# Small matrix products on two or on all four 64x64 tiles of TensorE, with half of the state copied across partitions

### What is the reference?

```python
def moore_penrose_pinv(a, iters=6):
    z = swapaxes(a, -1, -2) / init_scale
    for _ in range(iters):
        az = a @ z
        z = 0.25 * z @ (13.0 * I - az @ (15.0 * I - az @ (7.0 * I - az)))
    return z
...
attn2_inv = moore_penrose_pinv(attn2)
out = attn1 @ attn2_inv @ (attn3 @ v)
```

### Which lines change?

The first quarter of each unit is computed as before, on the tiles whose input and output partitions are the same. The second quarter's products go crosswise: input from one half of the partitions, output to the other. `four_tiles` orders a unit's products so that all four tiles take turns. What the second quarter's results meet on VectorE has to lie in the partitions of the output, so VectorE copies its state to the other half (`sx`). The second quarter's `dt` then sits in crossed partitions, as `s2` does, and its second product comes home. `et` of that quarter is formed in two halves. The moving operands of the products go from 96 to 80 columns, those of `z_w` to 16. TensorE waits for both quarters of a unit at once, and signals them from its last four products.

```diff
-        st = sb("st", [P, 2, PU, WIDE])
-        dt = sb("dt", [P, 2, PU, WIDE])
+        st = sb("st", [P, 2, PU, SG])
+        sx = sb("sx", [P, 2, PAIRS, SG])
+        dt = sb("dt", [P, 2, PU, SG])
...
+        def four_tiles(un):
+            for i in range(PAIRS):
+                for half in range(2):
+                    for hh in range(2):
+                        yield 2 * un + half, half * PAIRS + i, i, head_rows[hh], head_rows[hh ^ half]
...
+                def tiles(un, out_cols, lhs, rhs, done):
+                    for n, (q, slot, i, r, c) in enumerate(four_tiles(un)):
+                        ins = eng.matmul(ps_p[q][c, out_cols(i)], lhs(r, slot), rhs(r, slot), start=True, stop=True,
+                                         skip_group_check=True)
+                        if n in (4 * PAIRS - 3, 4 * PAIRS - 1):
+                            ins.then_inc(done, 1)
...
-                    for q in range(4):
-                        apart(eng, s_z, (s_it, (n - 1) * 4 + q + 1))
-                        product(st, st, q, s_m1)
-                        if q % 2 == 1:
-                            between(q // 2)
-                    for q in range(4):
-                        apart(eng, s_z, (s_e, (n - 1) * 4 + q + 1))
-                        product(s2, dt, q, s_m2)
-                        if q % 2 == 1:
-                            between(2 + q // 2)
+                    for un in range(2):
+                        apart(eng, s_z, (s_it, (n - 1) * 4 + 2 * un + 2))
+                        tiles(un, lambda i: slice(i * WIDE, i * WIDE + SG), lambda r, m: st[r, un, m, 0:LM],
+                              lambda r, m: st[r, un, m, :], s_m1)
+                        between(un)
+                    for un in range(2):
+                        apart(eng, s_z, (s_e, (n - 1) * 4 + 2 * un + 2))
+                        tiles(un, lambda i: slice(i * WIDE, i * WIDE + SG), lambda r, m: s2[r, un, m, :],
+                              lambda r, m: dt[r, un, m, :], s_m2)
+                        between(2 + un)
...
+                        crossed = q % 2 == 1
+                        if crossed:
+                            eng.wait_ge(s_it, (n - 1) * 4 + q + 1)
+                            for hh in range(2):
+                                eng.tensor_copy(sx[head_rows[1 - hh], un, :, :], st[head_rows[hh], un, pr, :])\
+                                   .then_inc(s_sx[un], 1)
                         nth(eng, s_s2, n - 1, 4, q)
-                        eng.scalar_tensor_tensor(dt[:, un, pr, r], st[:, un, pr, r], 3.0, src[:, :, r], ALU.mult, ALU.add)
-                        eng.scalar_tensor_tensor(dt[:, un, pr, w], st[:, un, pr, w], 4.0, src[:, :, w], ALU.mult, ALU.add)
-                        eng.tensor_tensor(et[:, un, pr, :], src[:, :, w], st[:, un, pr, w], ALU.add).then_inc(s_e, 1)
+                        if crossed:
+                            eng.wait_ge(s_sx[un], n * CROSSING)
+                        own = sx[:, un, :, :] if crossed else st[:, un, pr, :]
+                        eng.scalar_tensor_tensor(dt[:, un, pr, r], own[:, :, r], 3.0, src[:, :, r], ALU.mult, ALU.add)
+                        eng.scalar_tensor_tensor(dt[:, un, pr, w], own[:, :, w], 4.0, src[:, :, w], ALU.mult, ALU.add)
+                        if not crossed:
+                            ins = eng.tensor_tensor(et[:, un, pr, :], src[:, :, w], st[:, un, pr, w], ALU.add)
+                        else:
+                            for hh in range(2):
+                                home, c = head_rows[hh], head_rows[1 - hh]
+                                ins = eng.tensor_tensor(et[home, un, pr, :], src[c, :, w], st[home, un, pr, w], ALU.add)
+                        ins.then_inc(s_e, 1)
```

More of the change, by code:

```diff
@@ L1008, in build @@
         s_it = sem("state_ready")
+        s_sx = sems("state_crossed", 2)
         s_m1 = sem("first_product")
@@ L1044, in build @@
         GROUPS = NU // 2
+        CROSSING = 2
         SLOTS = 4 * ITERS
@@ L1105, in _ @@
             def _(eng):
-                def begin(g, first=False):
[L1107 to L1137, removed]
@@ new lines, in begin, with begin_s0 @@
+                def begin(g, first=False):
+                    for un in range(2):
+                        if first:
+                            apart(eng, s_z, (s_ab[un], g + 1))
+                        else:
+                            apart(eng, s_z, (s_ab[un], g + 1), (s_wb[un], g))
+                        tiles(un, lambda i: slice(i * LM, (i + 1) * LM), lambda r, n: a_cur[r, un, n, :],
+                              lambda r, n: ident2[r, :], s_at)
+                def begin_s0(g, units=range(2)):
+                    for un in units:
+                        apart(eng, s_z, (s_atc, g * 4 + 2 * un + 2))
+                        tiles(un, lambda i: slice(i * LM, (i + 1) * LM), lambda r, n: a_t[r, un, n, :],
+                              lambda r, n: a_t[r, un, n, :], s_s0)
@@ new lines, in iteration @@
+                def iteration(n, between):
+                    for un in range(2):
[3 more added lines that the diff above has]
+                        between(un)
+                    for un in range(2):
+                        apart(eng, s_z, (s_e, (n - 1) * 4 + 2 * un + 2))
+                        tiles(un, lambda i: slice(i * WIDE, i * WIDE + SG), lambda r, m: s2[r, un, m, :],
+                              lambda r, m: dt[r, un, m, :], s_m2)
+                        between(2 + un)
@@ L1154, in z_w @@
                         apart(eng, s_z, (s_g, (n - 1) * 4 + 2 * un + 2))
[L1155 to L1160, removed]
+                        tiles(un, lambda i: slice(i * WIDE + LM, i * WIDE + SG), lambda r, m: a_cur[r, un, m, :],
+                              lambda r, m: st[r, un, m, LM:SG], s_wf[un])
                 def sim1(g, un, t):
@@ L1262, in output_end @@
                     if following:
-                        begin_s0(g + 2, (0, 1))
+                        begin_s0(g + 2, (0,))
                     for un in range(2):
@@ L1266, in output_end @@
                     if following:
-                        begin_s0(g + 2, (2, 3))
+                        begin_s0(g + 2, (1,))
                 def turn(g, following):
@@ L1279, in _ @@
                 begin_s0(0)
-                eng.wait_ge(s_z, 2)
                 with eng.Fori(1, ITERS + 1, 1) as k:
@@ L1298, in begin @@
                         if not first:
-                            eng.wait_ge(s_wf[un], g)
+                            eng.wait_ge(s_wf[un], 2 * g)
                         eng.activation(a_cur[:, un, :, :], b_a[:, un, :, :], ACT.Copy).then_inc(s_ab[un], 1)
@@ L1416, in iteration @@
                         r, w = slice(0, LM), slice(LM, SG)
-                        nth(eng, s_s2, n - 1, 4, q)
-                        eng.scalar_tensor_tensor(dt[:, un, pr, r], st[:, un, pr, r], 3.0, src[:, :, r], ALU.mult, ALU.add)
-                        eng.scalar_tensor_tensor(dt[:, un, pr, w], st[:, un, pr, w], 4.0, src[:, :, w], ALU.mult, ALU.add)
-                        eng.tensor_tensor(et[:, un, pr, :], src[:, :, w], st[:, un, pr, w], ALU.add).then_inc(s_e, 1)
+                        crossed = q % 2 == 1
[4 more added lines that the diff above has]
+                                   .then_inc(s_sx[un], 1)
+                        nth(eng, s_s2, n - 1, 4, q)
+                        if crossed:
[5 more added lines that the diff above has]
+                            ins = eng.tensor_tensor(et[:, un, pr, :], src[:, :, w], st[:, un, pr, w], ALU.add)
+                        else:
+                            for hh in range(2):
+                                home, c = head_rows[hh], head_rows[1 - hh]
+                                ins = eng.tensor_tensor(et[home, un, pr, :], src[c, :, w], st[home, un, pr, w], ALU.add)
+                        ins.then_inc(s_e, 1)
                         if q % 2 == 1:
@@ L1433, in z_w @@
                     for un in range(2):
-                        eng.wait_ge(s_wf[un], g + 1)
+                        eng.wait_ge(s_wf[un], 2 * g + 2)
                         for half in range(2):
@@ L1437, in z_w @@
                             for hh in range(2):
-                                r = slice(hh * LM, (hh + 1) * LM)
+                                r, c = head_rows[hh], head_rows[hh ^ half]
                                 ins = eng.tensor_scalar(wblk[r, un, half * PAIRS:(half + 1) * PAIRS, hh * D:(hh + 1) * D],
-                                                        src[r, :, LM:SG], rc[r, 0:1], None, ALU.mult)
+                                                        src[c, :, LM:SG], rc[c, 0:1], None, ALU.mult)
                         ins.then_inc(s_wb[un], 1)
@@ L1569, in nothing @@
                     pass
-                eng.memset(st[:, :, :, SG:WIDE], 0.0).then_inc(s_z, 1)
-                eng.memset(dt[:, :, :, SG:WIDE], 0.0).then_inc(s_z, 1)
                 eng.memset(wblk[:, :, :, :], 0.0).then_inc(s_z, 1)
```

(4 more changed lines are left out.)

### What did one profiled run look like?

How to read it: one execution, slowest core, us unless ns; L and a number is a source line. 1 busy time by engine, 2 the same in 40 slices (tenths; PEclk the granted TensorE clock), 3 DMA queues, 4 the chain that set the end, 5 groups by cost and what they waited for, 6 DMA issues and landing times.

```text
span 1067.2 us, 29161 instructions
## 1 busy us (share of the span) xinstructions
PE 957.3 (90%) x11098; PEld 685.2 (64%) x11098; DVE 624.7 (59%) x2345; ACT 466.5 (44%) x1321; POOL 276.3 (26%) x399
## 2 busy tenths in 40 slices
PE   4199999999998779998898898898899999999875
PEld 2045555555555439887687687688678678678562
DVE  3057777677675435756567467376366466476553
ACT  1045565655555314353353443344444434444432
POOL 1053434435343110006006006006004103304214
PEclk9699999999997999999999999999999999999997
DMA  3501112121110010000100100100100010000000
GB/s 123 142 31 62 59 50 69 49 66 43 49 41 31 20 41 19 22 22 2 42 22 2 42 22 2 42 21 2 42 16 8 2 41 22 2 23 21 17 5 20
DMA packets 43907, 36.15 MB, mean 34 GB/s; under 512 B 6428, under 2 KB 35612, under 8 KB 43804
## 3 DMA queue, kind: packets, MB, share of 16 engines
q1 hardware_dynamic: 43804, 34.60, 10.3%
HBM read 19.65 MB, written 15.21 MB: 33 GB/s over the span
## 4 chain that ended last, share of the span: by engine, by line
issue 45%; POOL 8%; PE 5%; DVE 3%; POOLq 1%; ACT 0%; DVEq 0%
POOL xn L1619 3%; POOL klblk L1599 3%; PE bank L1220 1%; POOL o_t L1611 1%; PE quad L1134 1%; POOLq L1616 1%; POOL brs L1606 1%; PE bank L1186 1%; DVE e L1448 1%; DVE mx L1447 0%; POOLq L1621 0%; PE bank L1216 0%; PE bank L1227 0%; DVE xd L1481 0%; PE bank L1200 0%
## 5 line engine op out<-in xcount | busy, mean ns | idle before, releaser
L1134 PE MATMUL quad<-st 64*64 64x96 f32 x3072 | 145.2, 247 | 27.3 <-issue 12.6
L1134 PEld LDWEIGHTS quad<-st 64*64 64x64 f32 x3072 | 132.3, 135 | 45.3 <-issue 44.0
L1134 PE MATMUL quad<-dt,s 64*64 64x96 f32 x3072 | 143.0, 245 | 4.6 <-DVE et L1420 4.6
L478 PE MATMUL bank<-pad,wconv 128*128 128x512 f32 x288 | 146.4, 612 | 0.0
L1134 PEld LDWEIGHTS quad<-dt,s 64*64 64x64 f32 x3072 | 129.4, 133 | 24.4 <-issue 22.2
L1610 POOL TENSOR_TENSOR seen<-ones 128x1 f32<-128x1 f32 x16 | 3.1, 193 | 484.4 <-DVE o_t L1456 484.4
L1320 ACT ACTIVATE st<-quad 128x256 f32<-128x256 f32 x160 | 56.5, 383 | 161.9 <-DVE st L1427 161.9
L1313 ACT ACTIVATE s<-quad 128x256 f32<-128x256 f32 x192 | 71.6, 384 | 120.0 <-PE quad L1134 119.9
L1418 DVE SCALAR_TENSOR_TENSOR dt<-st,quad 128x256 f32<-128x256 f32 x192 | 80.0, 417 | 59.0 <-ACT s L1313 58.0
L1427 DVE SCALAR_TENSOR_TENSOR st<-quad,et 128x64 f32<-128x64 f32 x192 | 38.8, 220 | 70.4 <-PE quad L1134 68.5
L478 PEld LDWEIGHTS bank<-pad,wconv 128*128 128x128 f32 x288 | 48.6, 194 | 33.3 <-issue 33.3
(11 more groups left out here) (203 smaller groups left out, 1686.1 us busy)
## 6 DMA issues: line engine op xcount, KB each, us to landing
xs<-in_x SPq DMA_DIRECT2D x32, 256.0 KB, 2.9
q_dram<-qsb SPq DMA_DIRECT2D x16, 256.0 KB, 2.0
a_dram<-a_st SPq DMA_DIRECT2D x16, 256.0 KB, 2.6
b_a<-a_dram SPq DMA_DIRECT2D x16, 256.0 KB, 4.9
b_q<-q_dram SPq DMA_DIRECT2D x16, 256.0 KB, 2.8
out<-fin SPq DMA_DIRECT2D x8, 512.0 KB, 3.5
band<-toep SPq DMA_DIRECT2D x8, 288.0 KB, 3.3
toep<-band SPq DMA_DIRECT2D x8, 256.0 KB, 4.0
```

The source lines that it names most:

```text
L478: ins = eng.matmul(ps_c[:, :], wconv[:, tap, :], pad[:, par, :, dy:dy + SIDE, dx:dx + SIDE], start=(tap == 0), stop=(tap == KS * KS - 1))
L1134: ins = eng.matmul(ps_p[q][r, i * WIDE:(i + 1) * WIDE], lhs[r, un, pr.start + i, 0:LM], rhs[r, un, pr.start + i, :], start=True, stop=True ...
```

### How fast was the old version?

| | us |
|---|---|
| median of three runs | 1072.35 (1066.04 to 1073.49) |
| the profiled execution's own time | 1068.91 |
| its span | 1067.2 |
| TensorE matmuls busy (PE) | 957.3, 90% |
| TensorE weight loads busy (PEld) | 685.2, 64% |
| VectorE busy (DVE) | 624.7, 59% |
| ScalarE busy (ACT) | 466.5, 44% |
| GpSimd busy (POOL) | 276.3, 26% |

### Faster or slower?

Change in run time: +5.2%.

The changed kernel took 1126.37 us (median of four runs, 1124.32 to 1128.88), against 1072.79 us before: ratio 1.0515, 95% interval 1.0468 to 1.0563. It is slower by 54 us. Its profiled execution has a span of 1125.1 us.

What follows compares the result with a forecast made beforehand. TensorE was taken to bound the kernel (busy 73.94 of 80 us). From 1072 us, less 37 where output work fills gaps, plus 12 where iterations run alone, came 1047, lowered to 1040 us; range 990 to 1085.

Steps and rivals of the forecast that it cites:

- From first to last record a product goes from 1.3 to 0.8 us, 25 ns a record, since the crosswise tiles overlap in part: TensorE's 32-matmul products: 25 ns a matmul estimated (35 without overlap, 18 with full), taking 84 us off TensorE in seven turns.
- The copies and terms add 1.5 to 2 us of VectorE per iteration: VectorE's four 64x320 copies (0.3 to 0.48 us each) and two more terms: 9 to 12 us more per turn.
- Where the iteration runs alone it goes from 5.27 to about 6 us: Iterations without output work, 6 at the start and about 1.5 per turn: the longer chain gives back some 12 us.
- Where output work fills the gaps, 56 us are at stake, and new waits for VectorE take a third of them: Iterations interleaved with output work: two thirds of TensorE's 84 us are at stake, leaving 37 us gained after new VectorE waits.
- With the tiles not overlapping, 1093 us: Slow-side rival: TensorE saves only 37 us, copies add 1.2 us over 48 iterations (58 us); slower by over 1% given 0.18.

### Why was the prediction wrong?

The forecast was 1040 us, faster. The kernel took 1126 us against 1073 before, ratio 1.0515 (1.0468 to 1.0563).

**The main cause is the work that the crosswise layout adds on VectorE: it stands on each unit's chain between its two products, and costs more than the four tiles give.** With four tiles kept and VectorE's work as before (the second quarter then meets the wrong half of the state), the kernel took 985.6 us, ratio 0.924; with that work it took 1126.4. The difference is 141 us (137 by the ratios). It holds what the lower clock costs too, since the clock falls with the added work (0.937 to 0.863); how the loss divides between the two in the turns is not shown. The four tiles themselves gave 0.055 of the time before (some 59 us) without the added work, and 0.023 (some 24 us) with it. The narrower products together with TensorE's joint waits gave 23 us.

Point by point:

- *From first to last record a product goes from 1.3 to 0.8 us, 25 ns a record, since the crosswise tiles overlap in part.* They overlapped better: 32 records take 0.78 us with four tiles and 1.32 us with two, at the same 80 columns and a granted clock of 1.00. With 0.23 us for the last record alone that is some 18 ns from one record to the next against 35, or 0.55 us from first to last. By the Trainium skill, "TensorEngine Tiling (Array Packing)", Key Properties, tiles work independently and in parallel; the trace agrees. Where VectorE's waits brought the clock down (0.83 in the turns, 0.99 before) many products took 1.35 us again, and the mean busy time of the 192 products was 186.1 / 192 = 0.97 us.
- *The copies and terms add 1.5 to 2 us of VectorE per iteration.* Too small, in part by its own sum: four copies of 0.3 to 0.48 us and two terms of 0.22 are 1.6 to 2.4 us. Two more reasons do not show in a count of operations. With the iteration alone, VectorE's stretch of a unit (from its first term to the next unit's first) is 1.20 us with four tiles and no added work and 2.48 with it, 2.6 us per iteration of two units. The copies were cheap (0.32 us each), but here every operation that moves to another half of the partitions starts only when the one before it has ended (the first copy 0.25 us after the start of a 0.22 us `et`), where the next operation otherwise starts 0.13 us after that `et`. The second reason is GpSimd, below.
- *Where the iteration runs alone it goes from 5.27 to about 6 us.* It took 8.00 us. With idle products of TensorE in the waits, at the full clock, it took 7.31, so the chain through VectorE is 2.0 us of the growth and the clock 0.7.
- *Where output work fills the gaps, 56 us are at stake, and new waits for VectorE take a third of them.* This is the step that failed. Without the added work the seven turns shrank by 72.8 us (567.2 to 494.4), more than the 56; the added work then lengthened them by 118.9 us (to 613.3), not by 19. VectorE stood at 60% on average, and I took that as room. The engines work through the iteration in a fixed order, and both units' chains and the output work share one VectorE queue: a turn took 70.6 us without the added work and 87.6 with it, 17.0 us more, while VectorE's own busy time in a turn rose by (441.06 - 330.05)/7 = 15.9 us. That the two are near each other does not show that VectorE's time alone did it: TensorE's same instructions kept it busy for 7.2 us more in each turn at the lower clock. With two tiles the same added work made a turn 11.3 us longer, for 15.5 us of VectorE.
- *With the tiles not overlapping, 1093 us.* The outcome came on the slow side with the tiles overlapping fully. The half of this rival that said the copies lengthen every iteration was right, and too small at 1.2 us: the lone iteration grew by 2.7 us, and a kernel that kept VectorE's added work but put all products back on two tiles took 1146.6 us, not 1093.

A sum of the loss, worked out as if all of it were VectorE's: the split of `et` in two halves makes a unit's stretch 0.45 us longer (1.20 to 1.65), 96 times, 43 us; with the copies left out and the split kept the kernel took 1028.1 us, 38 more by the ratios than without either. The copies make the stretch 2.48 - 1.65 = 0.83 us longer, 80 us, and waits of VectorE for GpSimd add 21; the two together are 101 us, against 99 by the ratios from that kernel to the changed one. In all it is 144 us, against 141. That it comes so near is partly luck, since it has no term for the clock: ahead of the turns it gives 15 us (12 stretches) where 21.4 were lost, and in the turns 129 us where 118.9 were.

The 21 us are two collisions of VectorE with GpSimd. Once in a turn a pair of copies meets GpSimd's two sums of `o_t`, and once a small sum of VectorE meets GpSimd's last one; in the kernel before, the small sum starts 1.7 us ahead of that one (498.8 and 500.5), and they do not meet. Timeline of the changed kernel:

```profile
587.74 1.26 POOL L1618 TENSOR_TENSOR o_t<-o_t,v_all 128x512 f32<-128x512 f32 x1
...
588.58 2.06 DVE L1415 COPY sx<-st 64x320 f32<-64x320 f32 x2
...
589.19 1.26 POOL L1618 TENSOR_TENSOR o_t<-o_t,v_all 128x512 f32<-128x512 f32 x1
```

```profile
521.04 2.35 POOL L1630 TENSOR_TENSOR fin<-t,xn 128x1024 f32<-128x1024 f32 x1 [0.22 <-issue]
521.65 1.79 DVE L1505 TENSOR_TENSOR nibf<-first,idx_off 128x32 f32<-128x32 f32 x1
```

The pair of copies takes 2.06 instead of 0.68 us: the first copy 0.60 us, ending 0.18 us after GpSimd's first sum, the second 1.42 us, ending 0.19 us after the second sum (590.64 and 590.45). A sum of 32 columns takes 1.79 us and ends with GpSimd's 2.35 us one (523.44 and 523.39). In the kernel before, the same sum takes 0.19 to 0.27 us. The 168 copies in the turns have a mean of 379 ns against an undisturbed 322, 9.6 us; the seven sums have a mean of 1902 ns against 226, 11.7 us. The Trainium skill, "SBUF — State Buffer", Who interferes with whom, says that VectorE's copies in the two-port mode, and its operations with two SBUF inputs while GpSimd reads SBUF, contend with GpSimd for a shared pair of ports, and that the one issued second is blocked until the first finishes; the times agree in both cases. The small sum's delay does reach TensorE: its waits for what is made from that sum were 7.7 us in all without the added work and 18.3 with it. No run took these meetings away by themselves, so that all 21 us reach the end is argued, not shown.

Position matters, but less than amount. With the same copies moved ahead of the first quarter's terms the kernel took 1095.3 us, ratio 1.023: 30 us came back, because the first unit's copies then lie in a wait. The second unit's still stand in VectorE's queue, and VectorE's busy time in the turns was the same.

The lower clock is a part, not the cause. With TensorE's waits filled by idle products the lone iteration went from 8.00 to 7.31 us at the full clock, of 5.27 before. In the turns the filler itself took TensorE's time, and the whole was slower (1143.0 us) at a higher clock (0.936), so how much the clock costs there stays open; TensorE's 50.6 us more of busy time in the turns, at a clock of 0.83 against 0.93 for the same instructions, is the size of what it can have cost in TensorE's own time, and no run shows how much of it lay on the chain. Where the iteration runs alone, the lower clock ate what the four tiles gave: 8.00 us with the copies on four tiles at a mean clock of 0.71, 7.88 with the copies on two at 1.00. The two-tile kernel with the copies is slower than the four-tile one although its clock is higher (0.923 against 0.863).

### What carries over to other kernels?

Before TensorE is made faster at another engine's expense, follow one unit of work round its loop and add up what stands between its products; the other engine's average idle share is not room on that chain. Here each microsecond that VectorE got in the turns made them 1.07 us longer with four tiles and 0.73 with two, and 0.84 with four tiles and the copies in a better place, although VectorE had been busy 60% of the time: the price of a microsecond depends on where it stands and on what is fast around it. Count operations that change the half of the partitions by their full length and not by their overlapped spacing, and look for a layout in which the four tiles need no copy: with the products alone, four tiles and narrower operands took the kernel to 0.924 of its time. That is what such a layout could give if it needed nothing else.

### What did the runs show of the hardware?

- All four 64x64 tiles overlap fully for float32 with distinct weights and distinct moving operands in the same partitions: 32 records of 80 columns take 0.78 us against 1.32 us on two tiles at a granted clock of 1.00, the last of them alone being 0.23 us.
- On VectorE, an operation on 128 partitions starts 0.13 us after a 0.21 us one, but after a change of partition half the next start is at the end: 0.23 us for two halves of `et`, and 0.25 us from `et` to the first copy (420.73 to 420.98). The Trainium skill, "VectorE: DVE Perf Modes", Two Vector instructions with no wait between them, describes such a hold when the start partitions of an operand change; the spacings agree.
- A copy of 64x320 float32 between partition halves took 0.32 us, less than the 0.42 us of a two-input operation over 256 columns.
- A VectorE sum of 32 columns took 1.79 to 2.18 us beside a GpSimd sum of 2.35 us, eight to ten times its usual 0.23 us.
